# Cross-attention scores with the context on the partitions, kept in SBUF, and two groups of chunks in place of a softmax step per chunk

## What was changed

Scores now have the context on partitions and all 256 tokens along the free axis, so that the exponentials are already in the layout that `weigh` reads, and `turn_p` is gone. ACT copies the scores of each chunk to SBUF (`keep_scores`). DVE takes the elementwise maximum of the chunks of a group (`max_scores`), folds it to one row block (`fold_max`), and PE turns that and later spreads the result over the partitions (`turn_max`, `spread_max`). The maximum is subtracted in SBUF (`subtract`: 15 on DVE, one on POOL), then exponentials are taken in place. There are two groups of four chunks; within a group `weigh` adds up in PSUM, and `gather` runs twice for each token tile. The row scale is multiplied into `g` (`scale_g`). Of the 14 low parts of the exponentials DVE takes 10 and POOL 4. The low parts of the turned chunks are 5 on DVE and 2 on POOL (before 3 and 4), those of the rows 3 and 4 (before 2 and 5). The second half of the expert weights is loaded after the last `weigh`; the orders on all engines are rewritten.

```diff
-    LAG = 2
-    STEPS = ([(k, 0) for k in range(LAG)] + [(k - LAG * t, t) for k in range(LAG, NC) for t in range(TT)]
-             + [(k, 1) for k in range(NC - LAG, NC)])
+    GROUPS = ((0, 1, 2, 3), (4, 5, 6, 7))
+    NG = len(GROUPS)
+    GROUP_OF = [g for g, chunks in enumerate(GROUPS) for _ in chunks]
+    STEPS = [(k, t) for chunks in GROUPS for t in range(TT) for k in chunks]
...
+            def load_early_w2(e):
+                sp.wait_ge(pv_done, STEP_OF[GROUPS[0][-1], TT - 1] + 1)
...
+            def load_late_w1(e):
+                sp.wait_ge(pv_done, NS)
+                load_w1(e)
...
+            def scores_high(k):
+                if k >= 2:
+                    pe.wait_ge(sc_ready, k - 1)
+                    pe.wait_ge(max_ready, MAXED[k - 2])
                 if k == 0:
                     pe.wait_ge(ld_turned[0], 16)
+                    for b in range(JB // 2):
+                        whole_scores(b)
+                    return
+                pe.wait_ge(tH_ready, k)
+                for b in range(JB):
                     for c in range(DC):
-                        pe.wait_ge(g32_ready[c], 1)
-                        last = mm(S_bank[n % 2], g32[:, c, own_rows], t0[:, c], start=(c == 0), stop=(c == DC - 1))
+                        pe.wait_ge(gH_ready, c + 1)
+                        mm(S_bank[k % 2][:, b], tH[:, k % T_RING, c, b * P:(b + 1) * P], gH[:, c], start=(b % 2 == 0 and c == 0),
+                           stop=False, skip_group_check=True)
+                    for c in range(DC):
+                        pe.wait_ge(gL_ready, c + 1)
+                        mm(S_bank[k % 2][:, b], tH[:, k % T_RING, c, b * P:(b + 1) * P], gL[:, c], start=False,
+                           stop=False, skip_group_check=True)
+
...
+            def scores_low(k):
+                if k == 0:
...
-                pe.wait_ge(tH_ready, k)
-                for c in range(DC):
-                    pe.wait_ge(gH_ready, c + 1)
-                    mm(S_bank[n % 2], gH[:, c, own_rows], tH[:, k % T_RING, c], start=(c == 0), stop=False)
-                for c in range(DC):
-                    pe.wait_ge(gL_ready, c + 1)
-                    mm(S_bank[n % 2], gL[:, c, own_rows], tH[:, k % T_RING, c], start=False, stop=False)
...
-            def turn_p(n):
-                pe.wait_ge(p_ready, n + 1)
...
-                    pe.wait_ge(pL_ready, FADES[n - 1])
-                for b in range(JB):
-                    last = transpose(pT_bank[:, b * P:(b + 1) * P], p_sb[:, n % P_RING, b * P:(b + 1) * P])
...
+            def turn_max(g):
+                pe.wait_ge(row_max_ready, g + 1)
...
+                for t in range(TT):
+                    last = transpose(turn_bank[:, t * P:(t + 1) * P], row_max[:, t * P:(t + 1) * P])
+                last.then_inc(turned_max, 1)
+
+            def spread_max(g):
...
+                mm(spread_bank[:, 0:TOK], ones_sq[:], diagonal[:], start=True, stop=True).then_inc(spread_done, 1)
...
-                left, right, width = ((pH, cH, D + 2), (pH, cL, D), (pL, cH, D + 2))[part]
+                    wait_low(pe, n)
+                left, right, width = ((pH, high_c(k), D + 2), (pH, low_c(k), D), (pL, high_c(k), D + 2))[part]
                 for b in range(JB):
-                    last = mm(A_bank[n % 2][:, 0:width], left[:, n % P_RING, b * P:(b + 1) * P],
-                              right[:, k % C_RING, b], start=(part == 0 and b == 0), stop=(part == 2 and b == JB - 1))
+                    last = mm(A_bank[t][:, 0:width], left[:, n % P_RING, b], right[:, b],
+                              start=(first and part == 0 and b == 0), stop=(final and part == 2 and b == JB - 1),
+                              skip_group_check=True)
...
+            def keep_scores(k):
+                act.wait_ge(s_done, k + 1)
+                act.wait_ge(qbk_done, 1)
+                if k in MAX_FIRST:
+                    act.wait_ge(max_ready, MAXED[k])
+                A(sc_of(k), S_bank[k % 2], ACT.Copy).then_inc(sc_ready, 1)
+
+            def keep_shift(g):
+                act.wait_ge(spread_done, g + 1)
...
+                A(shift_all[:], spread_bank[:, 0:TOK], ACT.Copy).then_inc(shift_all_ready, 1)
+
             def exps(n):
...
-                A(p_sb[:, n % P_RING], S_bank[n % 2], ACT.Exp, bias=shift[:, t, k % SHIFTS:k % SHIFTS + 1],
-                  scale=score_scale[:, t:t + 1]).then_inc(p_ready, 1)
...
+                wait_less(act, n)
+                A(sc_own(n), sc_own(n), ACT.Exp).then_inc(p_ready, 1)
+
...
                     act.wait_ge(pv_done, n - P_RING + 1)
-                dst = pH[:, n % P_RING] if STEPS[n][0] else p32[:]
-                A(dst, pT_bank, ACT.Copy).then_inc(pH_ready, 1)
+                A(pH[:, n % P_RING], sc_own(n), ACT.Copy).then_inc(high_act, 1)
...
+            def scale_g(d):
                 dve.wait_ge(g_done, d + 1)
-                V.tensor_copy(g32[:, d], g_bank[d][:, 0:TOK]).then_inc(g32_ready[d], 1)
+                dve.wait_ge(rstd_all_ready, 1)
+                V.tensor_tensor(g32[:, d], g_bank[d][:, 0:TOK], rstd_all[:], ALU.mult).then_inc(g32_ready, 1)
...
+            def max_scores(k):
+                dve.wait_ge(s_done, k + 1)
+                if k not in MAX_FIRST:
+                    dve.wait_ge(sc_ready, k + 1)
+                first = GROUPS[GROUP_OF[k]][0]
...
+                before = sc_of(first) if k == first + 1 else block_max[:]
+                V.tensor_tensor(block_max[:], S_bank[k % 2], before, ALU.max).then_inc(max_ready, 1)
+
+            def fold_max(g):
+                dve.wait_ge(max_ready, MAXED[GROUPS[g][-1]])
+                if g:
+                    dve.wait_ge(turned_max, g)
+                V.tensor_reduce(row_max[:], block_max[:].rearrange("p b i -> p i b"), AX.X, ALU.max).then_inc(row_max_ready, 1)
+
+            def column_max(g):
+                dve.wait_ge(turned_max, g + 1)
+                dve.wait_ge(qbk_ready, 1)
+                chain(V.tensor_reduce(own_max[:], turn_bank[:, 0:TOK].rearrange("p (t j) -> p t j", t=TT), AX.X, ALU.max))
+                chain(V.tensor_tensor(top[:, g], own_max[:], qbk_sb[:], ALU.add))
+                if g:
+                    chain(V.tensor_tensor(top[:, g], top[:, g], top[:, g - 1], ALU.max))
+                    chain(V.tensor_tensor(fall[:], top[:, g - 1], top[:, g], ALU.subtract))
+                V.tensor_tensor(shift[:, g], top[:, g], qbk_sb[:], ALU.subtract).then_inc(shift_ready, 1)
+
+            def diagonals(g):
+                dve.wait_ge(shift_ready, g + 1)
...
+                for t in range(TT):
+                    ins = V.tensor_scalar(diagonal[:, t * P:(t + 1) * P], ident[:], shift[:, g, t:t + 1], None, ALU.mult)
...
+            def subtract(n):
+                k, t = STEPS[n]
+                dve.wait_ge(shift_all_ready, GROUP_OF[k] + 1)
+                dve.wait_ge(sc_ready, k + 1)
+                V.tensor_tensor(sc_own(n), sc_own(n),
+                                shift_all[:, t * P:(t + 1) * P].unsqueeze(1).to_broadcast([P, JB, P]),
+                                ALU.subtract).then_inc(less_dve, 1)
...
+                wait_high(dve, n)
+                V.tensor_tensor(pL[:, n % P_RING], sc_own(n), pH[:, n % P_RING].bitcast(F32),
+                                ALU.subtract).then_inc(low_dve, 1)
+
+            def gather(g, t):
+                dve.wait_ge(pv_done, STEP_OF[GROUPS[g][-1], t] + 1)
+                got = A_bank[t][:, 0:D + 2]
+                if g == 0:
                     V.tensor_copy(acc[:, t], got).then_inc(acc_ready, 1)
...
+                    dve.wait_ge(fade_ready, g)
+                    dve.wait_ge(acc_ready, (g - 1) * TT + t + 1)
+                    V.scalar_tensor_tensor(acc[:, t], acc[:, t], fade[:, t:t + 1], got, ALU.mult,
+                                           ALU.add).then_inc(acc_ready, 1)
```

More of the change, by code:

```diff
@@ L26, in perceiver_block @@
     JB = CHUNK // P
-    LAG = 2
-    STEPS = ([(k, 0) for k in range(LAG)] + [(k - LAG * t, t) for k in range(LAG, NC) for t in range(TT)]
-             + [(k, 1) for k in range(NC - LAG, NC)])
+    GROUPS = ((0, 1, 2, 3), (4, 5, 6, 7))
+    NG = len(GROUPS)
+    GROUP_OF = [g for g, chunks in enumerate(GROUPS) for _ in chunks]
+    STEPS = [(k, t) for chunks in GROUPS for t in range(TT) for k in chunks]
     NS = len(STEPS)
-    FADES = [sum(1 for k, _ in STEPS[:n + 1] if k) for n in range(NS)]
     STEP_OF = {step: n for n, step in enumerate(STEPS)}
+    MAXED = [sum(1 for j in range(k + 1) if j not in (chunks[0] for chunks in GROUPS)) for k in range(NC)]
+    MAX_FIRST = (3, 7)
     XSCALE = float(D) ** -0.5
@@ L111, in perceiver_block @@
         table_junk = sbuf("table_junk", [P, 1])
-        wide_b = sbuf("wide_b", [P, 4, 512])
         v2 = sbuf("v2", [P, TT, GT, PAIRS, 2, VW])
[L115 to L118, removed]
+        with ExitStack() as early:
+            t0 = sbuf("t0", [P, DC, CHUNK], F32, early)
```

(254 more changed lines are left out.)

594 lines of the change are left out of this document (244 added, 350 removed).

## What the kernel has to compute

```python
q, k, v = q_in @ Wq + bq, k_v @ Wk + bk, k_v @ Wv + bv      # q_in: 256 x 256, k_v: 4096 x 256
attn = softmax(einsum('bid,bjd->bij', q, k) * SCALE, axis=-1)
out = einsum('bij,bjd->bid', attn, v)
...
x = x + cross(layernorm(x), ctx_1024)
x = x + self_attention(layernorm(x))
x = x + experts(layernorm(x))
```

## Where the time went without the edit

| what | value |
|---|---|
| median of 3 runs (lowest to highest) | 123.51 us (123.31 to 124.76) |
| the profiled execution | 122.26 us, span 120.4 us |
| PE busy, share of the span | 113.2 us, 94% |
| DVE busy | 82.1 us, 68% |
| ACT busy | 55.7 us, 46% |
| POOL busy | 29.2 us, 24% |
| the chain that ended last | PE 76%, DVE 13%, DMA 5% |
| moved by DMA | 29.90 MB, mean 248 GB/s |

### Its profile

The page is one execution under the profiler, slowest core; times in us unless marked ns, Lnnn a source line. Parts: engine busy times, 40 slices in busy tenths (PEclk is TensorE's granted clock), DMA queues, the critical chain, the costliest instruction groups (busy, mean ns, idle before and its releaser), DMA issues.

```text
span 120.4 us, 2381 instructions
## 1 busy us (share of the span) xinstructions
PE 113.2 (94%) x880; PEld 83.7 (69%) x880; DVE 82.1 (68%) x205; ACT 55.7 (46%) x106; POOL 29.2 (24%) x34
## 2 busy tenths in 40 slices
PE   5998969998999999999999999999989999999990
PEld 2356638677888989898898998777766345526550
DVE  1714799999999999998875954794895543033041
ACT  4015989855275587764542543546538101103011
POOL 6520699988000330240000013013002110000000
PEclk9999999999999999999999999999999999999999
DMA  3999998920799999999999999999932220000002
GB/s 65 405 389 388 415 386 313 390 80 8 261 381 405 416 422 430 415 390 252 211 231 234 239 260 407 411 420 407 366 124 105 102 89 19 0 0 5 0 0 87
DMA packets 8686, 29.90 MB, mean 248 GB/s; under 512 B 866, under 2 KB 2532, under 8 KB 7652
## 3 DMA queue, kind: packets, MB, share of 16 engines
q1 hardware_dynamic: 8388, 29.24, 67.8%
q10 hardware_dynamic: 288, 0.53, 1.1%
HBM read 29.50 MB, written 0.26 MB: 247 GB/s over the span
## 4 chain that ended last, share of the span: by engine, by line
PE 76%; DVE 13%; DMA 5%; issue 2%; ACT 1%; POOL 1%; SPq 0%; DVEq 0%; ACTq 0%
PE psum L594 16%; PE psum L478 11%; PE psum L756 6%; PE psum L777 6%; DMA wv_sb<-in_weights 5%; PE psum L546 4%; PE psum L556 4%; PE psum L549 4%; PE psum L482 3%; PE psum L632 3%; DVE wv_sb L1329 3%; PE psum L798 2%; PE psum L654 2%; PE psum L491 2%; PE psum L622 2%
## 5 line engine op out<-in xcount | busy, mean ns | idle before, releaser
L594 PE MATMUL psum<-c_hl,pH 128*128 128x258 f32 (+1 forms) x112 | 17.9, 293 | 0.5 <-ACT pH L1031 0.5
L594 PEld LDWEIGHTS psum<-c_hl,pH 128*128 128x128 f32 x112 | 15.3, 189 | 1.4 <-issue 0.7
L428 POOL TENSOR_TENSOR c_hl<-raw_ctx,c_hl 128x1024 fp32r<-128x1024 f32 x5 | 11.0, 2201 | 18.5 <-ACT c_hl L990 18.5
L1017 ACT ACTIVATE p_sb<-psum,shift,score_scale 128x512 f32<-128x512 f32 x16 | 12.4, 777 | 4.9 <-DVE shift L1279 1.9
L438 POOL TENSOR_TENSOR root<-base,neg_half 128x1 f32<-128x1 f32 (+1 forms) x8 | 4.6, 583 | 39.5 <-DVE base L1359 21.4
L1031 ACT ACTIVATE pH<-psum 128x512 fp32r<-128x512 f32 x14 | 8.3, 595 | 9.7 <-PE psum L478 8.2
L1277 DVE TENSOR_REDUCE chunk_max<-psum 128x1 f32<-128x512 f32 x16 | 11.0, 685 | 1.5 <-PE psum L556 1.3
L433 POOL TENSOR_TENSOR t_hl<-raw_turned,t_hl 128x1024 fp32r<-128x1024 f32 x4 | 9.6, 2390 | 6.8 <-ACT t_hl L983 6.8
L1295 DVE TENSOR_TENSOR pL<-psum,pH 128x512 fp32r<-128x512 f32 x14 | 9.6, 685 | 1.7 <-ACT pH L1031 1.6
L478 PE MATMUL psum<-ident,p_sb 128*128 128x128 f32 x64 | 9.7, 274 | 0.9 <-ACT p_sb L1017 0.7
L546 PE MATMUL psum<-t_hl,gH 128*128 128x512 f32 x28 | 10.0, 440 | 0.0
(11 more groups left out here) (174 smaller groups left out, 226.4 us busy)
## 6 DMA issues: line engine op xcount, KB each, us to landing
over_t<-in_L_ffn_w SPq DMA_DIRECT2D x5, 1024.0 KB, 14.9
over_c<-in_L_ffn_w SPq DMA_DIRECT2D x5, 1024.0 KB, 14.0
w_early<-in_L_ffn_w SPq DMA_DIRECT2D x4, 1024.0 KB, 11.3
raw_turned<-in_ctx_turned SPq DMA_DIRECT2D x7, 512.0 KB, 6.1
raw_ctx<-in_ctx_rows SPq DMA_DIRECT2D x7, 512.0 KB, 8.0
over_raw<-in_L_ffn_w SPq DMA_DIRECT2D x1, 1024.0 KB, 14.0
b_sb<-in_L_ffn_b SPq DMA_DIRECT2D x2, 512.0 KB
over_p<-in_L_ffn_w SPq DMA_DIRECT2D x1, 1024.0 KB, 21.7
```

What stands on the lines that cost most here:

```text
L428: nc.gpsimd.tensor_tensor(cL[:, k % C_RING], raw[:, k % RAW_RING], cH[:, k % C_RING, :, 0:D].bitcast(F32), ALU.subtract).then_inc(cL_ready ...
L594: last = mm(A_bank[n % 2][:, 0:width], left[:, n % P_RING, b * P:(b + 1) * P], right[:, k % C_RING, b], start=(part == 0 and b == 0), stop ...
L1017: A(p_sb[:, n % P_RING], S_bank[n % 2], ACT.Exp, bias=shift[:, t, k % SHIFTS:k % SHIFTS + 1], scale=score_scale[:, t:t + 1]).then_inc(p_re ...
```

## Timing with the edit

New time over old: 1.092, so slower.

The changed kernel takes 135.03 us (median of 4 runs, 134.07 to 136.07) against 123.41 us before: a ratio of 1.092, with a 95% interval of 1.078 to 1.106. It is slower, not faster. Medians here are of all runs of a kernel, and ratios leave out runs that took over 1.5% longer than its fastest. Its profiled execution took 136.07 us with a span of 134.3 us, and the mean granted TensorE clock was 0.918 of full speed, where it had been 0.999.

The account below looks back on a forecast made before the run. PE was taken to set the pace in the cross attention, with DVE becoming co-limit. Transposes removed (7.0 us) less about 1.5 us given back left some 5.5 us; counting 5.5 to 6 us saved, it predicted 117.8 us, between 113.5 and 121.5.

Parts of the forecast that it names:

- the last weights start later but have over 25 us until their products: Expert weights: the last loads start later, but with over 25 us until their products.
- The saving on TensorE: Cross attention: 7.0 us of transposes in 16 steps removed, about 1.5 us given back, some 5.5 us less PE work.
- 1.5 us of new work: PE in the cross attention: two rounds of turning and spreading the maximum, and spreading the row scale, about 1.5 us.
- DVE's load stays as it was: DVE: loses about 19 us, gains about 22 us less 2.7 us moved to POOL, so its load is unchanged.
- the wait near 20 us: PE's wait for low parts near 20 us gets shorter, since scores of three chunks run ahead; no size given.
- the turn between the groups: Cross attention: PE waits there while maximum, fold, turn, spread, subtraction and exponential follow each other; DVE co-limits; no size given.
- The strongest way to end slower: DVE: 25 SBUF subtractions at 1.09 us add 12 us, giving about 126 us; chance of slower 0.08.
- the forecast of the sign: Whole kernel: faster by over 2% with chance 0.78, within 2% 0.14, slower 0.08.

## Review

### Why the prediction was wrong

**The main cause is the arrival of the expert weights.** The change gives the weights' own slots to context, scores and exponentials, so their loads start at 47 us instead of 31 us, and twelve of the sixteen go out after 64 us. Among them stand two loads of an expert bias that repeat four rows 32 times each, and while those ran, the DMA moved 205 GB/s instead of 391. The kernel before lost DMA time in the same way, from 54 to 71 us, but from 35 to 64 us it had moved 7.6 MB more, and its tail waited for none of its loads. After the change the last weights landed at 123 us and TensorE stood waiting. Holding the loads back in the kernel before, with nothing else changed, made it 135.05 us in the fastest run and 137.62 to 138.56 us in three others, against 123.49 us. In the changed kernel, leaving out the loads of half of the weights gave 121.69 us, loading the biases without repetition 121.22 us, and spreading the repeated loads over more DMA engines 122.55 us, against 135.03 us. So the late start used up the slack, and the slow bias loads behind it cost the 12 to 14 us; each of the two alone stays hidden, the late start with plain bias loads and the slow bias loads with the early start of the kernel before.

The bias loads cost time twice. They hold down the rate from 80 to 102 us, and from 112 to 123 us what was left of the weights came at 110 GB/s and a share of 0.27, on about a quarter of the engines, in packets of 4 KB, although the bias had landed by 103.7 us. With plain bias loads the last such packet had ended at 104.4 us, without a stretch of that kind. That these are the engines which the bias had kept busy fits the numbers, but the trace doesn't tell which engine moved a packet.

The step that failed is the sentence that the last weights start later but have over 25 us until their products. The 25 us were there: with plain bias loads the first product with weights of the second half began at 104.5 us, 28 us after the last weighted sum. But no sum of the loads stood against them, and in the changed kernel the loads took 47 us, from 75.7 to 123.1 us. The second half alone, 8 MB at 415 GB/s, would have been through at about 96 us. What was left out is that the same in-order queue still held six loads of the first half and the biases, because almost nothing had been moved from 35 to 64 us, and that the bias loads run at half rate; the slow stretch stood in the page of the kernel before, as 211 to 260 GB/s between 54 and 72 us, and it wasn't asked what it was.

The Trainium skill, "DMA: Bandwidth & Descriptors", section "Rules for kernel authors", says that a load whose outermost dimension is smaller than 16 runs on at most that many engines. The trace agrees: the bias load has four rows outermost, and it moved 101 GB/s at a share of 0.27 where it ran alone.

**The saving on TensorE was right.** The prediction counted 16 x 0.44 = 7.0 us of transposes less 1.5 us of new work, 5.5 us. With plain bias loads and the centring of two projection weights moved behind the first maximum, TensorE was busy 107.7 us instead of 113.2 us, 5.5 us less, and the kernel took 116.81 us against 123.24 us of the kernel before beside it. The saving was there, and two waits covered it. That the number agrees to a tenth is partly luck: 4.3 us of it lie ahead of the end of the weighted sums, and 1.2 us behind it, where the prediction counted nothing. The forecast that DVE's load stays as it was came true as well, 82.3 us busy against 82.1.

**The cross attention ended later for a second reason.** The prediction said that the wait near 20 us would be shorter and that DVE would limit at the turn between the groups. At that turn TensorE waited 0.5 us for the fold. The costly wait, 3.60 us, came at the maximum of the first group, which the prediction didn't price; from 14 us to the last weighted sum TensorE was idle for 4.9 us, and 1.7 us before the change. The first maximum needs all four chunks, and DVE reached it late. The timeline of DVE in the kernel after (start us, us):

```profile
20.65 2.14 DVE L1442 TENSOR_SCALAR wv_sb<-w_mean 128x2 f32<-128x2 f32 x1
...
25.80 1.46 DVE L1442 TENSOR_SCALAR wproj_sb<-w_mean 128x2 f32<-128x2 f32 x1
...
28.44 3.75 DVE L1446 TENSOR_SCALAR wproj_sb<-wproj_sb 128x256 f32<-128x256 f32 x2
32.11 1.21 DVE L1369 TENSOR_TENSOR block_max<-psum,block_max 128x1024 f32<-128x1024 f32 x1
```

and of POOL in the same stretch:

```profile
20.55 2.21 POOL L481 TENSOR_TENSOR c_first<-raw_ctx,c_first 128x1024 fp32r<-128x1024 f32 x1 [3.23 <-ACT c_first L1064]
24.30 2.94 POOL L481 TENSOR_TENSOR c_first<-raw_ctx,c_first 128x1024 fp32r<-128x1024 f32 x1 [1.54 <-ACT c_first L1064]
27.43 2.21 POOL L481 TENSOR_TENSOR c_last<-raw_ctx,c_last 128x1024 fp32r<-128x1024 f32 x1 [0.19 <-ACT c_last L1064]
29.59 2.44 POOL L486 TENSOR_TENSOR t_hl<-raw_turned,t_hl 128x1024 fp32r<-128x1024 f32 x1
```

Each of the small DVE operations ends within 0.2 us of the end of a POOL subtraction: 22.79 and 22.76, 27.26 and 27.24, 32.19 and 32.03 us. Moved to stretches in which POOL was mostly idle, the two-element operation took 0.17 us and a pair of centrings 0.62 us. So 2.14 + 1.46 + 3.75 us became 0.17 + 0.17 + 0.62 us, and about 6.4 us of DVE's time there was waiting, by these ends for POOL. The Trainium skill, "SBUF — State Buffer", section "SBUF: two separate sides", tells of a pair of SBUF ports that DVE (in some forms of instruction) and GpSimd hold in turn for a whole instruction; the ends of these rows agree with that.

TensorE (PE in the rows) stood idle for 3.60 us, from 31.7 to 35.3 us, for the maximum:

```profile
35.32 0.69 PE L546 MATMUL psum<-ident,row_max 128*128 128x128 f32 x2 [3.60 <-DVE row_max L1375]
```

Its clock was granted at 1.00 until 33.9 us and at 0.50 (1.2 GHz) from there to 40.7 us, so two score products took 0.43 us instead of 0.24. From the turning of that maximum to the end of the scores made beside it passed 6.2 us, and 3.8 us where the centring had been moved away. With the centring moved away the kernel took 128.72 us, the weighted sums ended at 70.3 us instead of 75.6 us, and the clock never fell in this stage. How much of this 6.3 us is the earlier maximum and how much the clock was not separated.

**The strongest way to end slower did not come.** The prediction gave 0.08 to a slower kernel, by SBUF subtractions at the slow rate of 2.177 us for 1024 elements, read from the rows' low parts. They took 0.685 us for 512 and 1.214 us for 1024. That rate was the mean of two operations: one of 1.23 us, and one of 3.13 us that began at 27.66 us beside a POOL subtraction from 27.50 to 29.71 us. So the slow one fits the wait for POOL told above, and it stood in the trace of the kernel before. The time left the range by another way: the forecast of the sign failed in the tail, not on DVE's rate.

### What to carry to other kernels

When a change takes buffers, list the loads that used them with the time at which each can now start, and sum the bytes behind them in the same queue up to the last product; a tail that was TensorE's can become DMA's though no byte was added. A stretch of full DMA share at half the usual rate in the profile before can become the loss of a change that starts loads later, as here, so look for a load with few rows outermost and split it over the engines. Before work in a serial chain such as a maximum over chunks is put on DVE, move independent small operations out of the stretches in which POOL works.

### What the runs showed of the hardware

- A bias load of four rows, each repeated to 32 partitions, took about a quarter of the DMA engines when nothing ran behind it (share 0.27, 101 GB/s; its packets of 4 KB took 159 ns each). With weight loads behind it, all engines were busy at 205 GB/s, and the trace's records of packets of 8 KB show 566 to 754 ns (medians of 5 us each) against 309 ns elsewhere. As four loads of 32 partitions the same bias held the rate down for about 5 us instead of 22, with packets of 8 KB at 433 ns; with plain rows they stayed at 309 ns. So packets are slow where repeated rows run beside other loads, and with four rows outermost that lasts long. Why they slow down is open.
- A DVE operation on two elements per partition took 2.14 us beside a POOL subtraction and 0.17 us away from it.
- While TensorE stood idle for 3.60 us its granted clock fell to 0.50, and stayed there for the first 5.4 us of work after it; the same happened in the tail, at 0.51 from 102 to 112 us after it had waited for the bias. In the tail this probably cost little of itself, since the products then waited for weights until 123 us. The clock does not fall each time: of the four runs with plain bias loads and the centring in its place, two show a mean granted clock of 1.000 over the whole run (120.04 and 120.35 us; the others 122.09 and 123.63 us).
